# Filling a graph network's output with x1 early and letting layer 1's scatters add to it

### What is the reference?

```python
x = x + _L0_gnn_ref(h, edge_index, edge_attr_8, ...)      # x is now "x1"
h = jnp.maximum(_layernorm(x, axis=-1), 0.0)
# layer 1, for each edge e and all pairs (in, out) of 16 x 16 features
w_m = (efeat @ W_msg + b_msg).reshape(E, in_f, -1)
w_a = (efeat @ W_attn + b_attn).reshape(E, in_f, -1)
h_src = feat[src][:, :, None]
e1, e2 = w_m * h_src, w_a * h_src
attn = softmax of e2 over the edges that share dst
ft = jax.ops.segment_sum(e1 * attn, dst, num_segments=N)
x = x + ft.sum(axis=1)
```

### What was edited?

The node phase stores each block of x1 a second time, to `out`, on SyncE's queue, one block behind the store to `x1_tab`. Layer 1's scatters go to `out` and not to `ft_tab`, with `compute_op=ALU.add`: the DMA adds the 64-byte row to what lies in HBM. GpSimd waits for the fill after its first four gathers. The clearing of `ft_tab` (6.4 MB, from ScalarE's queue in layer 0), the loads of `ft_tab`, VectorE's additions, the stores of `out` at the end, and the 7 gathers of x1 for the boundary rows are gone; the 7 boundary scatters add as well, and wait for all earlier scatters.

```diff
@@ SyncE, node phase
+            def fill_out(k):
+                j, n = blocks(k)
+                whole = n if k < NB - 1 else n - 1
+                sp.dma_start(bass.AP(out.tensor, j * BW * C, [[LC, P], [BW * C, whole], [1, LC]]),
+                             hb[:, j * LC:(j + whole) * LC].rearrange("p (j m) -> p j m", m=LC)).then_inc(n_pre, 16)
+                if whole < n:
+                    sp.dma_start(...).then_inc(n_pre, 16)
...
                 store_x1(k)
                 if k + 2 < NB:
                     load_x(k + 2)
+                if k >= 1:
+                    fill_out(k - 1)
+            fill_out(NB - 1)
@@ SyncE, end
+            sp.wait_ge(n_pre, 16 * (NB + 1))
             sp.wait_ge(l1_put[0], 128 * (NCH // 2 + 1))
             sp.wait_ge(l1_put[1], 128 * (NCH // 2))
-            for k in range(3):
-                load_ft(k)
-            for k in range(NB):
-                store_out(k)
-                if k + 3 < NB:
-                    load_ft(k + 3)
@@ GpSimd
-            pool.wait_ge(s_zeroed_ft, 64)
             pool.wait_ge(n_out, 16 * NB)
...
-                    pool.indirect_dma_start(out=ft_tab, out_offset=bass.IndirectOffsetOnAxis(ap=sc1[b][:, t:t + 1], axis=0),
-                                            in_=fts[b][:, t, :], in_offset=None,
-                                            bounds_check=N - 1, oob_is_err=False).then_inc(l1_put[b], 16)
+                    pool.indirect_dma_start(out=out, out_offset=bass.IndirectOffsetOnAxis(ap=sc1[b][:, t:t + 1], axis=0),
+                                            in_=fts[b][:, t, :], in_offset=None, compute_op=ALU.add,
+                                            bounds_check=NOUT - 1, oob_is_err=False).then_inc(l1_put[b], 16)
...
             for c in range(4):
                 gather1(0, c)
+            pool.wait_ge(n_pre, 16 * (NB + 1))
...
-            for g in range(EG):
-                pool.indirect_dma_start(out=end_x1[:, g, :], out_offset=None, in_=x1_tab, ...)
-            for k in range(3):
-                pool.wait_ge(f_out[k], 16 * (len(range(k, NB, 3)) + (k == (NB - 1) % 3)))
+            pool.wait_ge(l1_put[0], 128 * (NCH // 2 + 1))
+            pool.wait_ge(l1_put[1], 128 * (NCH // 2))
             pool.wait_ge(b_fc, 1)
             for g in range(EG):
                 pool.indirect_dma_start(out=out, out_offset=bass.IndirectOffsetOnAxis(ap=idx_e[:, g:g + 1], axis=0),
-                                        in_=end_ft[:, g, :], in_offset=None,
+                                        in_=end_ft[:, g, :], in_offset=None, compute_op=ALU.add,
                                         bounds_check=NOUT - 1, oob_is_err=False).then_inc(b_put, 16)
@@ ScalarE
-            clear(ft_flat, s_zeroed_ft)
@@ VectorE, end
-            add_x1(0) ... add_x1(NB - 1)
             dve.wait_ge(b_f, 1)
-            dve.wait_ge(b_x1, 16 * EG)
-            V.tensor_tensor(end_ft.rearrange("p g c -> p (g c)"), bank[0][0:EP, 0:EG * C],
-                            end_x1.rearrange("p g c -> p (g c)"), ALU.add).then_inc(b_fc, 1)
+            V.tensor_copy(end_ft.rearrange("p g c -> p (g c)"), bank[0][0:EP, 0:EG * C]).then_inc(b_fc, 1)
```

More of the change, by code:

```diff
@@ L82, in gnn_kernel @@
     msg_tab = nc.dram_tensor("msg_tab", [T + 1, P, C], F32, kind="Internal").ap()
-    ft_tab = nc.dram_tensor("ft_tab", [N, C], F32, kind="Internal").ap()
     x1_tab = nc.dram_tensor("x1_tab", [N, C], F32, kind="Internal").ap()
@@ L117, in gnn_kernel @@
         idx_e = sb("idx_e", [EP, EG], I32)
-        idx_x = sb("idx_x", [EP, EG], I32)
         count_sb = sb("count_sb", [P, P])
@@ L244, in gnn_kernel @@
         end_ft = carve(EP, EG * C).rearrange("p (g c) -> p g c", g=EG)
-        end_x1 = carve(EP, EG * C).rearrange("p (g c) -> p g c", g=EG)
-        fin = [carve(P, NN * C) for _ in range(3)]
         assert place[0] <= top1, (place[0], top1)
@@ L263, in gnn_kernel @@
         s_zeroed = sem("s_zeroed")
-        s_zeroed_ft = sem("s_zeroed_ft")
         s_zeroed_row = sem("s_zeroed_row")
@@ L318, in gnn_kernel @@
         n_out = sem("n_out")
+        n_pre = sem("n_pre")
         n_in = sem2("n_in")
@@ L375, in gnn_kernel @@
         b_fc = sem("b_fc")
-        b_x1 = sem("b_x1")
         b_s = sem("b_s")
@@ L380, in gnn_kernel @@
         b_put = sem("b_put")
-        f_in = [sem(f"f_in{k}") for k in range(3)]
-        f_sum = sem("f_sum")
-        f_out = [sem(f"f_out{k}") for k in range(3)]
         def wait_pos(eng, s, value):
@@ L417, in gnn_kernel @@
         x1_blk = x1_tab.rearrange("(j p l) c -> p j (l c)", p=P, l=NL)
-        ft_blk = ft_tab.rearrange("(j p l) c -> p j (l c)", p=P, l=NL)
         agg_blk = agg_tab.rearrange("j p m -> p j m")
@@ L567, in store_x1 @@
                              ).then_inc(n_out, 16)
+            def fill_out(k):
[4 more added lines that the diff above has]
+                if whole < n:
+                    sp.dma_start(bass.AP(out.tensor, (j + whole) * BW * C, [[LC, LAST], [1, LC]]),
+                                 hb[0:LAST, (j + whole) * LC:(j + n) * LC]).then_inc(n_pre, 16)
             load_agg(0)
@@ L736, in _ @@
                 scatter1(0, c)
[L738 to L742, removed]
-            for g in range(EG):
-                pool.indirect_dma_start(out=end_x1[:, g, :], out_offset=None, in_=x1_tab,
-                                        in_offset=bass.IndirectOffsetOnAxis(ap=idx_x[:, g:g + 1], axis=0)
-                                        ).then_inc(b_x1, 16)
-            for k in range(3):
-                pool.wait_ge(f_out[k], 16 * (len(range(k, NB, 3)) + (k == (NB - 1) % 3)))
+            pool.wait_ge(l1_put[0], 128 * (NCH // 2 + 1))
+            pool.wait_ge(l1_put[1], 128 * (NCH // 2))
             pool.wait_ge(b_fc, 1)
@@ L978, in _ @@
             agg_flat = agg_tab[0:NJ, :, :].rearrange("j p m -> (j p m)").rearrange("(p k n) -> p k n", p=P, k=28)
-            ft_flat = ft_tab.rearrange("n c -> (n c)").rearrange("(p k n) -> p k n", p=P, k=28)
             def clear(flat, zeroed):
@@ L1077, in _ @@
             act.wait_ge(s_flagst, 16)
-            act.wait_ge(s_zeroed_ft, 64)
+            act.wait_ge(s_zeroed, 64)
+            act.wait_ge(s_zeroed_row, 16)
             act.wait_ge(s_wstack, 16 * 9)
@@ L1319, in edge_setup @@
                 link(V.tensor_scalar(idx_e[:, :], e_2, SKIP, None, ALU.add))
-                link(V.tensor_scalar(idx_x[:, :], e_2, SKIP, float(N - 1), ALU.add, ALU.min))
                 V.memset(dq.rearrange("p (t e) -> p t e", e=P)[:, :, 0:1], 0.0)
@@ L1754, in _ @@
             V.memset(bm_c[:, :, 0:1], 0.0)
[L1755 to L1760, removed]
             for h in range(2):
@@ L1768, in _ @@
             ins.then_inc(b_d, 1)
-            add_x1(0)
-            add_x1(1)
             dve.wait_ge(b_x, 2)
@@ L1778, in _ @@
                 link(V.tensor_tensor_scan(bm_m[:, h, :], bm_c[:, h, :], bm_a[:, h, :], 0.0, ALU.mult, ALU.add))
-                add_x1(2 + h)
             for h in range(2):
@@ L1783, in _ @@
             ins.then_inc(b_q, 1)
-            for k in range(4, NB):
-                add_x1(k)
             dve.wait_ge(b_f, 1)
-            dve.wait_ge(b_x1, 16 * EG)
-            V.tensor_tensor(end_ft.rearrange("p g c -> p (g c)"), bank[0][0:EP, 0:EG * C],
-                            end_x1.rearrange("p g c -> p (g c)"), ALU.add).then_inc(b_fc, 1)
+            V.tensor_copy(end_ft.rearrange("p g c -> p (g c)"), bank[0][0:EP, 0:EG * C]).then_inc(b_fc, 1)
 _OUTS = [((NOUT, C), 'float32')]
```

### Where does the old version spend its time?

The page is one execution under the profiler, slowest core; times in us unless marked ns, Lnnn a source line. Parts: engine busy times, 40 slices in busy tenths (PEclk is TensorE's granted clock), DMA queues, the critical chain, the costliest instruction groups (busy, mean ns, idle before and its releaser), DMA issues.

```text
span 2070.4 us, 39049 instructions
## 1 busy us (share of the span) xinstructions
PE 1619.2 (78%) x7733; PEld 1194.6 (58%) x7733; DVE 1759.0 (85%) x3495; ACT 1154.5 (56%) x2603; POOL 1214.9 (59%) x1196
## 2 busy tenths in 40 slices
PE   2688888888888757539989898988989898898911
PEld 1455555555555455317777776777777677777711
DVE  5888888888888849849989999999999999999852
ACT  1434444444444455117767777777777777777720
POOL 6555565655556000044777777777777777777531
PEclk9889999999999978869999999999999999999955
DMA  6533333333333252542222222222222222222165
GB/s 197 178 75 72 75 76 78 72 75 77 75 77 74 61 144 64 141 118 55 74 62 56 80 56 81 57 69 68 60 78 57 81 57 74 64 61 78 33 157 156
DMA packets 287575, 173.11 MB, mean 84 GB/s; under 512 B 103618, under 2 KB 269406, under 8 KB 287384
## 3 DMA queue, kind: packets, MB, share of 16 engines
q1 hardware_dynamic: 230100, 143.95, 24.5%
q0 software_dynamic: 38240, 9.70, 4.9%
q10 hardware_dynamic: 19142, 18.56, 2.7%
HBM read 104.85 MB, written 68.07 MB: 84 GB/s over the span
## 4 chain that ended last, share of the span: by engine, by line
PE 28%; DVE 21%; DMA 15%; issue 13%; ACT 8%; SPq 8%; POOL 6%; ACTq 1%; DVEq 1%; POOLq 0%
DMA arena<-in_dst_dram 9%; PE psum L766 8%; PE psum L786 4%; PE psum L776 3%; ACT arena L1005 3%; POOL ft_tab L721 3%; SPq L591 2%; DMA out_dram<-arena 2%; POOL arena L711 2%; DVE arena L1675 2%; DVE arena L1700 2%; DVE arena L1722 2%; SPq L621 2%; DVE arena L1683 2%; PE psum L925 1%
## 5 line engine op out<-in xcount | busy, mean ns | idle before, releaser
L711 POOL DMA_INDIRECT arena<-x_tab,arena x392 | 380.5, 971 | 311.8 <-DMA arena<-in_src_cols_dram 193.4
L680 POOL DMA_INDIRECT arena<-in_x_dram,arena x392 | 391.9, 1000 | 277.8 <-DMA arena<-in_x_dram 154.3
L721 POOL DMA_INDIRECT ft_tab<-arena x392 | 425.5, 1086 | 132.2 <-issue 112.1
L1675 DVE TENSOR_TENSOR arena<-psum,arena 128x512 f32<-128x512 f32 x392 | 268.5, 686 | 28.3 <-PE psum L894 23.0
L936 PE MATMUL psum<-arena 128*128 128x256 f32 x784 | 236.0, 393 | 41.3 <-ACT arena L1159 41.1
L766 PE MATMUL psum<-w_sb,arena 128*128 128x256 f32 x784 | 230.5, 445 | 34.7 <-ACT arena L997 28.5
L1700 DVE TENSOR_TENSOR_SCAN arena<-arena,psum 128x256 f32<-128x256 f32 x392 | 246.6, 672 | 0.2 <-PE psum L917 0.2
L894 PE MATMUL psum<-wstack,arena 99*128 99x512 bf16 x392 | 151.5, 387 | 85.5 <-DMA arena<-in_dst_dram 76.7
L766 PEld LDWEIGHTS psum<-w_sb,arena 128*128 128x128 f32 x784 | 166.4, 224 | 86.3 <-ACT arena L997 30.1
L947 PE MATMUL psum<-arena 128*128 128x256 f32 x784 | 201.4, 379 | 2.3 <-DVE arena L1683 2.3
L925 PE MATMUL psum<-arena 128*128 128x256 f32 x784 | 202.1, 380 | 0.0
(11 more groups left out here) (201 smaller groups left out, 3359.5 us busy)
## 6 DMA issues: line engine op xcount, KB each, us to landing
agg_tab<-arena SPq DMA_DIRECT2D x392, 68.0 KB
arena<-flag_tab SPq DMA_DIRECT2D x49, 512.0 KB
arena<-in_dst_dram SPq DMA_DIRECT2D x49, 512.0 KB
row_tab<-arena SPq DMA_DIRECT2D x784, 4.0 KB
agg_tab<-arena ACTq DMA_DIRECT2D x4, 1666.0 KB
arena<-agg_tab SPq DMA_DIRECT2D x8, 816.0 KB, 4.9
arena<-in_x_dram SPq DMA_DIRECT2D x50, 128.0 KB, 2.2
arena<-in_x_dram,arena POOLq DMA_INDIRECT x392
```

Source lines behind the costliest of these rows:

```text
L680: pool.indirect_dma_start(out=xin[q][:, b, t, :], out_offset=None, in_=x, in_offset=bass.IndirectOffsetOnAxis(ap=src0[q][:, b * CT + t:b * ...
L711: pool.indirect_dma_start(out=rows1[b][:, t, :], out_offset=None, in_=x1_tab, in_offset=bass.IndirectOffsetOnAxis(ap=src1[b][:, t:t + 1], ...
L721: pool.indirect_dma_start(out=ft_tab, out_offset=bass.IndirectOffsetOnAxis(ap=sc1[b][:, t:t + 1], axis=0), in_=fts[b][:, t, :], in_offset= ...
L1675: V.tensor_tensor(En[k % 8][:, t, :, :].rearrange("p m (o i) -> p m o i", i=C), bank[t][0:P, :].rearrange("p (m o i) -> p m o i", m=2, i=C ...
```

### How fast was the old version?

| | before |
| --- | --- |
| time, median of 3 runs (range) | 2076.52 us (2069.44 to 2076.94) |
| the profiled execution: time, and its span | 2072.52 us, 2070.4 us |
| busy PE, VectorE (DVE), ScalarE (ACT), GpSimd (POOL) | 78%, 85%, 56%, 59% |
| mean data rate over the span | 84 GB/s |
| granted TensorE clock, mean | 0.929 |

### What was expected?

The prediction took the kernel's end to be bound by DMA, output stores and then boundary scatters. It summed 32 + 2 - 6 - 12 = 16 us off 2076.5, so 2060 us, and predicted 2058 us, range 2038 to 2095.

### Faster or slower?

The kernel now needs 9.0% more time.

The changed kernel takes 2262.31 us (median of 4 runs, 2257.18 to 2265.2) against 2076.73 us (median of 4, 2069.44 to 2077.5): a ratio of 1.0899, interval 1.0866 to 1.0933. The profiled execution has a span of 2263.4 us, against 2070.4 us.

A forecast was written before the change was run, and what follows sets the result against it.

The forecast's parts named there:

- GpSimd waits 193 us in layer 1 for index loads, 3.9 us a chunk or 0.5 us for each scatter, so up to half a microsecond more of issue is covered.: In layer 1, GpSimd's waits for index loads were claimed to hide up to 0.5 us of longer issue for each scatter.
- The issue of the adding scatter, at nothing in the sum: In layer 1, GpSimd's extra issue time was taken as covered up to half a microsecond, with no term of its own.
- The route to a slower kernel: Adding scatters take GpSimd 1.6 us or more, or land 2 us later; 49 chunks stretch 1-2 us, about 2110 us; slower 0.18.
- The landing, priced at 12 us as the open term: In layer 1, reading the old row delays each adding scatter's landing, largely uncovered: 0.3 us a chunk, 49 chunks, 12 us lost.
- The end, 32 us gained: At the kernel's end, output stores and their traffic go, leaving boundary computation, fold, copy and 9.5 us of scatters: 32 us gained.
- The fill, 6 us lost: Before layer 1, 6.4 MB more on the queue storing x1 delays the last x1 store and first index loads: 6 us lost.
- The clearing that goes, 2 us back: In layer 0, dropping the clearing of the table of sums was claimed to give back perhaps 2 us.
- The sum without the scatter's cost, 2048 us: Whole kernel: the forecast time if the adding scatter's 12 us or so were left out, 2048 us.

### Why was the prediction wrong?

It forecast 2058 us (2038 to 2095) and faster; measured were 2262.31 us, slower by 9%. The main cause is that an indirect scatter with `compute_op=ALU.add` takes GpSimd 1.66 us and a plain one 1.09 us, 392 times, on the engine that already paced layer 1, the part from 946.8 to 1966.9 us. With the addition alone taken out of the changed kernel it took 2045.37 us; with the addition alone put into the kernel before, that one took 2280.24 us. The rows that are added are not what costs: with nearly all of them skipped GpSimd still took 1.65 us for each adding scatter, and the kernel 2252.03 us.

- **"GpSimd waits 193 us in layer 1 for index loads, 3.9 us a chunk or 0.5 us for each scatter, so up to half a microsecond more of issue is covered."** This is the step that failed. The total was divided by 49 without a look at its pieces: 171.2 us of it were one wait, through the node phase. From 1200 to 1800 us GpSimd was busy 462.5 us, and 137.9 us went in 0.3 us gaps between instructions: it was full. Four more gathers a chunk that nobody reads, with plain scatters, showed that nothing was covered: between the first and the last reduce of layer 1 they took 252.5 us of GpSimd, and that stretch grew by 242.9 us; the 9.6 us between are what its other DMAs and their gaps took less, not slack.
- **The issue of the adding scatter, at nothing in the sum.** This term follows from the false slack: only the landing was priced, at 12 us. The scatter is 0.58 us longer to issue, 226.6 us in all, of which 215.2 us fall between the first and the last reduce, and that stretch grew by 213.6 us. The route to a slower kernel named adding scatters of 1.6 us or more, but let a chunk grow by 1 to 2 us, to about 2110 us, where 8 x 0.58 is 4.6 us. 16 indirect DMAs with their gaps of 0.3 us, 8 x (0.99 + 0.30) + 8 x (1.66 + 0.30), are 26.0 us a chunk; the trace has 25.9 us.
- **The landing, priced at 12 us as the open term.** VectorE does wait 245.8 us for scatters, but with plain scatters and four more gathers a chunk it waited 268.7 us for them. The releaser named is the last link: GpSimd got to the scatter late. A landing did grow too: the seven boundary scatters took 3.0 us from issue to landing (median) where plain ones took 2.1 us. What that is worth in layer 1 was not isolated, but with nearly all rows skipped the kernel was only 10 us faster, in one run.
- **The end, 32 us gained.** Right in its mechanism: 25.3 us measured, and 30.5 us with plain scatters. Several sizes were off. The first boundary scatter of before started at 2055.88 us and not 2060.9 us, which was the fifth: the chain of waits had listed its longest pieces only. So its scatters and their landing took 14.5 us and not 9.5 us, and with adding ones, of 1.47 to 1.49 us each in place of 0.94 to 0.98 us, 17.7 us. The fold and the copy took 6.7 us and not 4. The products ended 4.7 us sooner after the last reduce, where 1.8 us was forecast.
- **The fill, 6 us lost.** The first gather of layer 1 came 4.9 us later, through SyncE's issue of the last fills. The node phase's DMAs had room for them: 174 GB/s from 800 to 900 us against 123 before.
- **The clearing that goes, 2 us back.** None: the gather that ends layer 0 started at 729.25 us, against 728.93 us. Those transfers had been hidden.
- **The sum without the scatter's cost, 2048 us.** With plain scatters the changed kernel took 2045.37 us, 26.9 us less than the 2072.29 us of the kernel before beside it, where the terms of the end, the fill and the clearing gave 28 us. So what surrounds the failed step was sized about right in sum, with errors in the parts.

The Trainium skill says, in "DMA: Bandwidth & Descriptors", section "SWDGE vs HWDGE vs iDMA", that DMAs issued from GpSimd have their descriptors computed by software on that engine. The runs fit that: an adding scatter of almost no rows still held GpSimd for 1.65 us.

### What carries over to other kernels?

Before pricing a longer instruction on an engine that isn't the busiest by its share, take one steady stretch and add the engine's busy time and its issue gaps; if they fill the stretch it paces the loop, at 59% of the whole span too. Split a wait total into its pieces by the count and the longest one before dividing it by the turns of a loop. And letting a DMA do the addition is not free of an engine: here it moved 1.7 us of VectorE's work for each of 8 blocks and 0.4 us for the ninth, partly hidden, to 0.58 us of GpSimd's for each of 392 instructions, nearly none of it hidden.

### What did the runs show of the hardware that was not expected?

GpSimd's time for an adding indirect scatter of 128 rows of 64 bytes is 1.54 us at least, whether its rows are in bounds or nearly all skipped, against 0.97 us for a plain one. The queue's packets change with it. These are the software queue's rows of the DMA view from 1200 to 1800 us (packets, MB, share of 16 engines), before and after:

```profile
q0 software_dynamic: 14400, 3.29, 5.2%
```

```profile
q0 software_dynamic: 32348, 2.66, 14.5%
```

452 plain instructions made 14400 packets, 32 each. After, 184 gathers at 32 leave some 26,500 packets for 185 adding scatters, 143 each, for the same 64-byte rows. The seven boundary scatters, of 112 rows, went from 224 packets to 896, from 32 to 128 each. With the rows skipped the packets stay:

```profile
q0 software_dynamic: 32656, 1.75, 4.7%
```

but their share of the DMA engines falls from 14.5% to 4.7%. So reading and writing the rows loads the DMA engines, which had room, and something that stays when the rows are skipped loads GpSimd, which had none. That it is the work of preparing these additional packets fits the counts, but wasn't isolated.
